# A depthwise 5x5 convolution on TensorE: VectorE's patch transposes moved inside a pair, and the second half of the totals moved behind a product

**Profiler page.** One profiled execution on the slowest core, in us unless ns is written; L12 is line 12 of the kernel. 1 busy time (PEld: TensorE's weight loads), 2 busy tenths in 40 slices (PEclk: granted clock), 3 DMA queues, 4 the chain that ended last, 5 costly groups with the idle time before them and its releaser, 6 DMA issues.

```text
span 2170.2 us, 74278 instructions
## 1 busy us (share of the span) xinstructions
PE 2121.3 (98%) x25696; PEld 1556.6 (72%) x25696; DVE 1875.1 (86%) x2731; ACT 1865.0 (86%) x3058; POOL 1495.1 (69%) x1285
## 2 busy tenths in 40 slices
PE   6999999999999999999999999999999999999997
PEld 4677777777777777777777777777777777777775
DVE  6888888888888888888888888888888888888886
ACT  5888888888888888888888888888888888889882
POOL 1667777677776677776777766777767777767775
PEclk9999999999999999999999999999999999999999
DMA  9799999999999999999999999999999999999996
GB/s 198 183 252 251 254 254 253 254 255 252 255 252 260 256 251 259 254 253 252 258 255 252 259 253 254 254 254 252 254 257 254 254 251 257 255 253 253 257 239 156
DMA packets 1114708, 538.51 MB, mean 248 GB/s; under 512 B 65968, under 2 KB 1114544, under 8 KB 1114576
## 3 DMA queue, kind: packets, MB, share of 16 engines
q1 hardware_dynamic: 1111040, 535.56, 99.1%
q10 hardware_dynamic: 3536, 1.79, 0.4%
HBM read 268.65 MB, written 268.44 MB: 247 GB/s over the span
## 4 chain that ended last, share of the span: by engine, by line
PE 72%; POOL 14%; issue 10%; ACT 1%; DVE 1%; DMA 1%; POOLq 0%; ACTq 0%; DVEq 0%
PE wide L220 53%; PE crossed L227 17%; POOL xt L447 12%; PE totals L284 2%; POOL bands L441 2%; DMA xt<-x_dram 1%; ACT u L385 0%; ACT unused L367 0%; POOLq L445 0%; DVE z L506 0%; PE wide L324 0%; DVE patches L489 0%; ACT unused L353 0%; ACTq L159 0%; DVE sums L538 0%
## 5 line engine op out<-in xcount | busy, mean ns | idle before, releaser
L220 PE MATMUL wide<-patches,bands 64*64 64x480 f32 x12288 | 1938.3, 572 | 4.4 <-DVE patches L489 2.8
L447 POOL TENSOR_TENSOR xt<-xt,z 128x532 f32<-128x532 f32 x1024 | 1337.6, 1323 | 639.9 <-DVE z L506 639.2
L220 PEld LDWEIGHTS wide<-patches,bands 64*64 64x64 f32 x12288 | 989.2, 132 | 229.2 <-issue 7.7
L227 PE MATMUL crossed<-patches,bands 64*64 64x128 f32 x12288 | 1005.6, 273 | 14.4 <-DVE z L506 1.7
L227 PEld LDWEIGHTS crossed<-patches,bands 64*64 64x64 f32 x12288 | 766.5, 132 | 310.0 <-issue 260.0
L497 DVE STREAM_TRANSPOSE z<-wide 128x960 f32<-128x960 f32 x512 | 605.7, 1183 | 200.7 <-PE wide L220 187.2
L489 DVE STREAM_TRANSPOSE patches<-u 128x1216 f32<-128x1216 f32 x512 | 718.4, 1403 | 1.3 <-ACT u L385 1.2
L367 ACT ACTIVATE unused<-xt,minus_mean 128x1024 f32<-128x1024 f32 x512 | 589.1, 1151 | 22.1
L385 ACT ACTIVATE u<-xt,shift,scale 128x1024 f32<-128x1024 f32 x512 | 594.2, 1233 | 4.4 <-DVE shift L478 3.8
L353 ACT ACTIVATE unused<-xt 128x1024 f32<-128x1024 f32 x504 | 535.4, 1062 | 23.8 <-DMA xt<-x_dram 6.3
L506 DVE STREAM_TRANSPOSE z<-crossed 64x256 f32<-64x256 f32 x1024 | 458.5, 448 | 38.9 <-PE crossed L227 2.7
(11 more groups left out here) (21 smaller groups left out, 126.3 us busy)
## 6 DMA issues: line engine op xcount, KB each, us to landing
xt<-x_dram SPq DMA_DIRECT2D x2040, 128.0 KB, 3.2
out_dram<-xt SPq DMA_DIRECT2D x2032, 128.0 KB, 2.7
out_dram<-xt SPq DMA_DIRECT2D x24, 64.0 KB, 1.9
xt<-x_dram ACTq DMA_DIRECT2D x8, 128.0 KB, 9.2
out_dram<-xt ACTq DMA_DIRECT2D x8, 64.0 KB, 2.1
xt<-taps_dram ACTq DMA_DIRECT2D x4, 48.0 KB
mask<-band_mask_dram ACTq DMA_DIRECT2D x1, 15.0 KB
```

The costliest lines, as they stand in the source:

```text
L220: return nc.tensor.matmul(wide[halves[half], (j * CG + c) % WIDES, 0:WIDE * BLK], weights(c, rows, shift, half), moving(j, c, rows, shift) ...
L227: return nc.tensor.matmul(crossed[halves[1 - half], (j * PAIRS + c // 2) % CROSSINGS, at:at + CROSSED * BLK], weights(c, rows, shift, half ...
L447: nc.gpsimd.tensor_tensor(result, result, z[:, c % ZR, :, 0:OUTW], ALU.add).then_inc(added, 1)
```

**Old kernel.**

| what | value |
|---|---|
| time, median of 3 runs | 2180.22 us (2179.28 to 2180.88) |
| profiled execution's own time, and its span | 2172.82 us, 2170.2 us |
| TensorE busy, mean granted clock | 2121.3 us (98%), 0.998 |
| VectorE busy | 1875.1 us (86%) |
| ScalarE busy | 1865.0 us (86%) |
| GpSimd busy | 1495.1 us (69%) |
| DMA | 538.51 MB, mean 248 GB/s |

**Task.**

```python
POS_IDX = np.array([0, 2, 4, 10, 14, 20, 22, 24])
NEG_IDX = np.array([6, 7, 8, 11, 13, 16, 17, 18])
buf = buf.at[:, :, POS_IDX].set(tap)
buf = buf.at[:, :, NEG_IDX].set(-tap)
...
g = v.reshape(B_, G, C_ // G, H_, W_)          # G = 32
m = jnp.mean(g, axis=(2, 3, 4), keepdims=True)
s = jnp.var(g, axis=(2, 3, 4), keepdims=True)
return ((g - m) / jnp.sqrt(s + eps)).reshape(v.shape)
...
x = x + conv(_gn(x), kernel)                    # padding 2, one filter per channel
```

**Modification.** VectorE makes the patches two pairs ahead instead of three, and does so between a pair's swapped blocks and its wide blocks. On TensorE the first half of the totals stays where it was, in channel 1 ahead of the crossed products; the second half goes from the end of channel 1 to channel 2, behind that channel's first wide product.

```diff
-AHEAD = 3
+AHEAD = 2
...
                 if lead:
                     to_wide(j, c, lower, 0, 1, start=True)
+                if between is not None and c == EVENT + 1:
+                    between(upper)
                 if late:
                     pe.wait_ge(lower_wide, n)
                     pe.nop(nofuse=True)
...
-                if between is not None:
+                if between is not None and c == EVENT:
                     between(lower)
...
                 if later:
                     to_crossed(*two, upper, 0, 1, stop=True).then_inc(crossed_made, 1)
-                if between is not None:
-                    between(upper)
...
-                    channel(t * CG + c, j, c, statistics if c == EVENT and not last else None)
+                    channel(t * CG + c, j, c, statistics if not last else None)
...
                     if p == 0 and not last:
                         scale_of(t + 1)
-                    from_wide(t, p)
+
                     if not (last and ahead >= PAIRS):
                         to_patches(t + ahead // PAIRS, j + ahead // PAIRS, ahead % PAIRS)
+                    from_wide(t, p)
```

**Forecast.** The prediction took ScalarE's ring, with its wait for the totals, to bound the kernel. It took 0.17 us less per turn times 126 turns, 21 us, giving 2159 us, range 2136 to 2186 us.

**After the run.** The kernel now needs 0.8% more time.

| what | before | after |
|---|---|---|
| time, median of 6 runs each, taken together | 2180.55 us (2178.25 to 2181.89) | 2197.9 us (2196.38 to 2198.58) |
| ratio, 95% interval | | 1.008 [1.0067, 1.0093] |
| profiled execution's own time, and its span | 2172.82 us, 2170.2 us | 2198.0 us, 2195.3 us |
| TensorE, VectorE, ScalarE busy | 2121.3, 1875.1, 1865.0 us | 2050.4, 1871.0, 1867.6 us |
| DMA | 248 GB/s | 245 GB/s |

What follows compares the result with a forecast made beforehand.

Steps and rivals of the forecast that it cites:

- what the move of the second half brings: TensorE at the totals: arriving early, its second half no longer waiting for the first; 0.15 to 0.3 us less per turn.
- The strongest way to the other side: First product ahead of the second half, and wide buffers freed later, delay totals 0.2 us a turn: 2205 us; slower, chance 0.17.
- Which ring sets the time: Of three rings turning almost together, ScalarE's was called tightest: 16.56 us a turn, all but about 1.6 us its own work.
- The gap on VectorE: Patches transpose fills VectorE's 187.2 us wait for wide products, about 0.37 us per pair; its loop falls about 1.3 us per turn.
- The cap by the DMA engines: The store and reload queue waits only 5.5 us in 400 for finished work, capping the gain near 1.4%, about 30 us.

**Why the prediction was wrong.**

The prediction was 2159 us with a range of 2136 to 2186 us, a gain of 21 us; the change cost 17 us (2180.55 to 2197.9 us, ratio 1.008 [1.0067, 1.0093]).

**The main cause.** ScalarE waits for the totals, small sums that TensorE makes in two halves, and goes on at the signal of the second half. That signal comes only once the wide product (480 columns) that the change put ahead of the second half has finished. In the trace of the changed kernel ScalarE goes on 0.50 us behind the modelled end of the totals' matmuls (0.04 us before), and 0.07 us behind the end of the product's second pass. The signal itself comes 0.047 us behind the end of that pass in all 95 turns between 300 and 1900 us. With the second half put ahead of that one product, in the same channel and with VectorE's new order kept, the kernel took 2177.0 us against 2177.39 us of the kernel before, the gap was 0.03 us, and the wait for the totals 1.40 us. With the totals moved and VectorE's order left alone it took 2187.61 us. The delay reaches the time through ScalarE, whose wait for the totals grew from 1.60 us before to 1.77 us per turn: 0.17 us times 126 is 22 us.

**The failed step: what the move of the second half brings.** The prediction expected 0.15 to 0.3 us per turn less wait, from VectorE's new order (TensorE arrives early at the totals) together with the move (TensorE no longer stands still between the halves). The first part came about: the new order alone cut the wait from 1.60 to 1.37 us, and to 1.45 us where fewer stores left ScalarE no waits for loads. The part that failed is the move: it added nothing to that even with the second half ahead of the product (1.40 us), and behind the product the wait became 1.77 us. The matmuls of the second half did start 0.31 us sooner after the last sum than before (0.94 us against 1.25). But they are 8 columns wide and stand behind two passes of a 480-column product, 0.56 us each in the records, and the step priced their place in the order as if only the start counted. The strongest way to the other side that the prediction named, at 0.2 us per turn, held both the product and the wide buffers that VectorE frees later to blame; the wait grew by 0.17, by the product, and the order that frees the buffers later cost nothing by itself (2177.04 us).

The Trainium skill, "TensorE: Matmul & The Clock Gate", section "The mechanism", says that matmuls start and end strictly in the order in which they stand, so that the last one issued is the last to finish. On the ends the trace agrees: ScalarE went on 0.07 us behind the end of the product at 1016.83 us, not at the modelled end of the totals at 1016.40 us. On the starts its records do not: the totals' first matmul is recorded at 1016.12 us, ahead of the product's second pass at 1016.27 us.

**Which ring sets the time.** The prediction held ScalarE's to be the tightest already before the change, because its own work and its wait for the totals added up to the turn of 16.56 us. They add up on any engine that waits for a single thing. One more ScalarE instruction per turn, which adds 0.20 us to ScalarE's work, cost the kernel before nothing (2178.06 against 2177.39 us): its wait fell from 1.60 to 1.31 us. In the changed kernel the same instruction cost 0.78%, 17 us (ratio 1.0158 [1.0141, 1.0175] instead of 1.008), of the 25 us that 0.20 us in 126 turns make, and the wait stayed at 1.76 us. So ScalarE's ring was not the limit before: about 0.3 us of its wait was room. The late totals used up that room and more, and made it the limit. What set the time before was not shown directly. It is narrowed to the exchange between TensorE and VectorE, since a new order of VectorE's work alone shortens the turn where the DMA engines allow it; they were close behind.

**The gap on VectorE.** The prediction expected the patches transpose to fill the 187.2 us that VectorE waited for wide products, and most of that to shorten its loop while another ring set the end. The gap was filled (idle time ahead of the wide transposes fell from 200.7 to 1.4 us). The turn did get shorter, where it was let: with an eighth of the stored channels left out, the new order alone took 2153.98 us against 2172.05 us of the kernel before with the same stores left out. That is 18 us, or 0.14 us per turn, where the prediction expected about 1.3 us of VectorE's own loop. It lies near the 0.17 us per turn that the prediction had as its sum, but that is luck: it came from the order, not from the moved totals.

**The cap by the DMA engines.** The prediction put it at about 30 us, from the 5.5 us in 400 for which the SyncE queue waited for finished work. There was no such room: with all stores, the new order alone took 2177.04 us, ratio 1.0004 [0.9995, 1.0014]. The DMA share of its stretches was 0.99 to 1.01 at 253 to 254 GB/s, and ScalarE now waited 25.8 us for loads between 300 and 1900 us. The issuing queue's wait did not show how full the engines were; the DMA share did, which was 1.00 to 1.02 in the same stretches of the kernel before. A full share told that nothing could be gained there, not that the DMA engines alone set the pace: with 6% fewer bytes the kernel before became only 8 us faster (2172.05 against 2180.5 us).

**Left open.** The whole change costs more (1.008) than the move of the totals alone (1.0046 [1.0029, 1.0063]), although the order by itself costs nothing. The wait for the totals is 1.77 us with both and 1.72 us with the move alone, and 0.05 us in 126 turns is about the difference of 0.0034, 7 us. Why the wait is longer with both was not tried.

**What to carry to other kernels.**

A short product that other engines wait for should stand ahead of the long ones: in these kernels its signal went out only once the long product issued before it had finished, even where its own matmuls were recorded as ended about 0.5 us sooner. That an engine's work and its one wait add up to a turn doesn't make it the pace-setter: give it a little more work per turn, and see whether the wait takes it up or the time does. Before counting a gain, look at the DMA share of the stretches, not at the waits of the queue that issues.

**What the runs showed of the hardware that was not expected.**

The modelled end of a small matmul is not the moment of its signal: behind two passes of 480 columns the waiting ScalarE went on 0.50 us and 0.56 us after the modelled end, in two kernels, and with nothing long ahead of it 0.03 to 0.04 us after it. The signal kept a fixed distance to the long product instead: 0.047 us behind the end of its second pass, in 95 turns of the changed kernel and in 96 with the move of the totals alone.

The DMA engines were full at 253 to 255 GB/s, loads and stores together, with 94% of the 1,114,708 packets between 512 B and 2 KB. With 6% fewer bytes (505.22 MB instead of 538.51) they carried 240 to 242 GB/s at a share of 0.94 to 0.97, and the new order became 23 us faster (2177.04 to 2153.98 us, on two chips whose runs of the kernel before were 3 us apart the other way).
